# Another order of the calls on every engine of an attention and mixture-of-experts kernel

**Profiler page.** One profiled execution on the slowest core, in us unless ns is written; L12 is line 12 of the kernel. 1 busy time (PEld: TensorE's weight loads), 2 busy tenths in 40 slices (PEclk: granted clock), 3 DMA queues, 4 the chain that ended last, 5 costly groups with the idle time before them and its releaser, 6 DMA issues. The chain is left out here.

```text
span 109.1 us, 2616 instructions; the slowest of 8 cores (108.4 to 109.2 us)
## 1 busy us (share of the span) xinstructions
PE 100.0 (92%) x932; PEld 82.7 (76%) x932; DVE 78.4 (72%) x188; ACT 62.4 (57%) x123; POOL 60.4 (55%) x70
## 2 busy tenths in 40 slices
PE   6999599998899988999998979999989999999990
PEld 6999478787688867879877638778677888888870
DVE  5546998786998669697898852899991766979111
ACT  0434717976477688799586255965566283546020
POOL 5370742689999898795910477074748185404000
PEclk9999999999999999999999999999999999999999
DMA  2536028144187879000000000000000000030003
GB/s 63 108 80 119 6 73 190 51 121 87 33 173 194 195 170 293 18 0 6 0 0 6 0 3 0 0 0 0 0 6 0 0 0 0 0 96 0 0 0 96
DMA packets 7844, 5.96 MB, mean 55 GB/s; under 512 B 1073, under 2 KB 7065, under 8 KB 7833
## 3 DMA queue, kind: packets, MB, share of 16 engines
q1 hardware_dynamic: 7236, 5.47, 20.1%
q10 hardware_dynamic: 597, 0.35, 1.7%
HBM read 3.08 MB, written 0.52 MB: 33 GB/s over the span
## 5 line engine op out<-in xcount | busy, mean ns | idle before, releaser
L467 POOL TENSOR_TENSOR hid_lo<-hid,hid_hi 128x512 fp32r<-128x512 f32 x14 | 18.1, 1303 | 21.6 <-ACT hid_hi L592 21.6
L333 POOL TENSOR_TENSOR kz<-qk_in,mask_s 112x1232 fp32r<-112x1232 f32 x7 | 15.7, 2261 | 4.6 <-DMA qk_in<-qk_part 4.6
L539 ACT ACTIVATE pT<-exp_ps 128x512 f32<-128x512 f32 (+1 forms) x24 | 13.4, 593 | 3.9 <-PE exp_ps L884 3.9
L669 DVE TENSOR_REDUCE mx<-score_ps 128x8 f32<-128x616 f32 x16 | 12.8, 798 | 1.9 <-PE score_ps L863 1.3
L592 ACT CAST hid_hi<-hid 128x512 fp32r<-128x512 f32 x16 | 9.9, 620 | 6.6 <-DVE hid L750 4.1
L884 PE MATMUL exp_ps<-qk_in,kz 112*128 112x128 f32 (+1 forms) x96 | 12.4, 265 | 0.0
L884 PEld LDWEIGHTS exp_ps<-qk_in,kz 112*128 112x128 f32 (+1 forms) x96 | 10.4, 169 | 2.2 <-issue 1.2
L675 DVE RECIPROCAL rden<-pv_ps 128x128 f32<-128x128 f32 x8 | 7.6, 954 | 4.4 <-PE pv_ps L899 4.4
L863 PE MATMUL score_ps<-kz,qk_in 96*128 96x308 f32 x32 | 8.3, 340 | 2.6 <-DVE qk_in L635 1.5
L779 PE MATMUL score_ps<-warm_s 128*128 128x128 f32 x34 | 7.5, 396 | 1.0 <-POOL warm_s L409 1.0
L779 PEld LDWEIGHTS score_ps<-warm_s 128*128 128x128 f32 x34 | 6.8, 298 | 1.1 <-POOL warm_s L409 1.0
(11 more groups left out here) (177 smaller groups left out, 261.5 us busy)
## 6 DMA issues: line engine op xcount, KB each, us to landing
qk_in<-qk_part SPq DMA_DIRECT2D x9, 128.0 KB, 3.3
qk_in<-qk_part SPq DMA_DIRECT2D x9, 77.0 KB, 2.9
win_f<-in_win SPq DMA_DIRECT2D x2, 288.0 KB, 4.3
vin_f<-in_vin SPq DMA_DIRECT2D x2, 288.0 KB, 5.7
wout_f<-in_wout SPq DMA_DIRECT2D x2, 288.0 KB, 6.0
x_s<-in_x SPq DMA_DIRECT2D x2, 128.0 KB, 2.7
x_s<-in_x SPq DMA_DIRECT2D x1, 256.0 KB, 4.5
out<-win_f SPq DMA_DIRECT2D x1, 256.0 KB, 2.3
```

The source lines that it names most:

```text
L333: return eng.tensor_tensor(kz[:, n % 4, :, :].rearrange("p u (l k) -> p u l k", l=QUART), qk_in[:, j, :, 2 * TOK + KEYS * i:2 * TOK + KEYS ...
L467: pool.tensor_tensor(hid_lo[:, s, :], hid[:, s, :], hid_hi[:, s, :].bitcast(F32), ALU.subtract).then_inc(pool_lo_ok, 1)
L539: act.activation(pT[rows, n % 2, 4 * c:4 * c + 4, :], exp_bank(i)[rows, :].rearrange("p (t q) -> p t q", t=4), ACT.Exp, scale=SCALE).then_ ...
L669: dve.tensor_reduce(mx[:, n, 8 * h:8 * h + 8].rearrange("p (u l) -> p u l", u=2), score_ps.rearrange("p (u c) -> p u c", u=2)[:, :, 0:QUAR ...
```

**Old kernel.**

| | before |
|---|---|
| time, median of 3 runs | 111.21 us |
| profiled execution, its own time | 111.17 us |
| its span (first to last instruction, slowest core) | 109.2 us |
| busy: TensorE / VectorE / ScalarE / GpSimd | 99.7 / 78.5 / 62.5 / 60.3 us |
| TensorE busy, 0 to 20 us | 17.40 us |
| TensorE busy, 20 to 80 us | 56.26 us |
| TensorE busy, 80 to 100 us | 20.00 us |
| TensorE busy, 100 to 109.2 us | 6.03 us |

**Reference program.**

```python
x = x + xattn(layernorm(x), ctx)      # ctx: 77 keys; 16 heads of 8; biases on q, k, v and out
    # q = n @ w_q + b_q; k, v = ctx @ w_kv + b_kv
    # softmax(q k^T / sqrt(8)) v, then @ w_out + b_out
x = x + ffn(layernorm(x))
    # g = sigmoid(n @ gate_w.T); top 4 of 16 experts, weights normalised to sum 1
    # routed = sum_e weight_e * (silu(n @ win_e) * (n @ vin_e)) @ wout_e   (hidden 64)
    # shared = (silu(n @ ws_in) * (n @ vs_in)) @ ws_out                    (hidden 128)
```

**Change tried.** The four strings are changed and nothing else: the calls of each engine are the same ones in another order, but for one more `warm` call on TensorE (18 instead of 17). Buffers, waits and tiles stay. On TensorE `turn_q:0` and `project_q_direct:0` go behind two `project_v` calls; `project_k:1` goes ahead of `score:0`; towards the end `hidden:17` goes ahead of `down:10`. VectorE takes `low_q_direct:0` ahead of `values:0`, and both `times_value:16` and `times_value:17` ahead of `low:14`. On GpSimd few calls swap places.

```diff
 PE_ORDER = """
 warm:0 warm:1 warm:2 warm:3 warm:4 warm:5 warm:6 warm:7 warm:8
-warm:9 turn_k:0 warm:10 warm:11 warm:12 project_k:0 project_k_direct:0 warm:13 turn_q:0
-warm:14 warm:15 warm:16 project_v:0 project_q_direct:0 project_q:0 project_v:1 turn_k:1 score:0
-project_k:1 project_v:2 score:1 project_v:3 turn_max:0 score:2 output_bias:0 shifted:0 shifted:1
-turn_q:1 score:3 shifted:2 turn_k:2 project_q:1 turn_max:1 attend:0 shifted:3 shifted:4
-project_v:4 shifted:5 project_k:2 project_out:0 attend:1 turn_q:2 project_v:5 score:4 project_q:2
-turn_k:3 score:5 project_out:1 project_v:6 turn_q:3 project_k:3 turn_max:2 score:6 project_q:3
...
-spread_comb:8 turn_comb:1 hidden:9 down:4 hidden:10 hidden:11 spread_comb:9 spread_comb:10 down:5
-down:6 down:7 spread_comb:11 hidden:12 hidden:13 spread_comb:12 hidden:14 spread_comb:13 down:8
-spread_comb:14 hidden:15 turn_sum:8 spread_comb:15 hidden:16 down:9 spread_comb:16 down:10 down:11
-hidden:17 down_tokens:16 down:12 down:13 down:14 down:15 down_tokens:17 turn_sum:17
+warm:9 turn_k:0 warm:10 warm:11 warm:12 project_k:0 project_k_direct:0 warm:13 warm:14
+warm:15 warm:16 warm:17 project_v:0 project_v:1 turn_q:0 project_q_direct:0 project_q:0 turn_k:1
+project_k:1 score:0 turn_q:1 project_v:2 project_q:1 score:1 project_v:3 output_bias:0 turn_max:0
+score:2 turn_k:2 shifted:0 shifted:1 project_k:2 score:3 shifted:2 project_v:4 turn_max:1
+attend:0 shifted:3 shifted:4 score:4 project_v:5 project_out:0 shifted:5 score:5 turn_q:2
+turn_k:3 attend:1 project_q:2 project_k:3 turn_max:2 score:6 project_v:6 shifted:6 shifted:7
...
+down:3 spread_comb:8 down:4 down:5 turn_comb:1 hidden:9 hidden:10 spread_comb:9 hidden:11
+spread_comb:10 down:6 spread_comb:11 hidden:12 down:7 hidden:13 spread_comb:12 down:8 spread_comb:13
+hidden:14 turn_sum:8 spread_comb:14 hidden:15 hidden:16 spread_comb:15 down:9 spread_comb:16 hidden:17
+down:10 down:11 down:12 down:13 down_tokens:16 down:14 down:15 down_tokens:17 turn_sum:17
 """

 ACT_ORDER = """
-turned_k:0 high_k:0 high_k_direct:0 turned_q:0 high_q_direct:0 high_q:0 turned_k:1 high_k:1 maxima:0
-norm1:2 norm1:3 expo:0 expo:1 turned_q:1 expo:2 turned_k:2 maxima:1 high_q:1
+turned_k:0 high_k:0 high_k_direct:0 turned_q:0 high_q_direct:0 high_q:0 turned_k:1 norm1:2 norm1:3
+high_k:1 turned_q:1 high_q:1 maxima:0 turned_k:2 expo:0 expo:1 high_k:2 expo:2
...
 """

 DVE_ORDER = """
-preset:0 stats1:0 stats1:1 mean1:0 mean1:1 norm1:0 norm1:1 low_k:0 low_k_direct:0
-bias_rows:0 keys:0 values:0 stats1:2 low_q_direct:0 mean1:2 low_q:0 stats1:3 maximum:0
-mean1:3 values:1 maximum:1 values:2 values:3 maximum:2 low_k:1 output_bias:0 maximum:3
+preset:0 stats1:0 stats1:1 mean1:0 mean1:1 norm1:0 norm1:1 low_k_direct:0 stats1:2
+stats1:3 mean1:2 mean1:3 bias_rows:0 low_k:0 keys:0 low_q_direct:0 low_q:0 values:0
+maximum:0 low_k:1 values:1 values:2 maximum:1 low_q:1 values:3 maximum:2 output_bias:0
...
-weigh:16 times_value:16 low:14 low:15 times_value:17 residual2:17
+weigh:16 times_value:16 times_value:17 low:14 low:15 residual2:17
 """

 POOL_ORDER = """
-preset_pool:0 scale1:0 preset_comb:0 keys:1 scale1:1 with_bias:0 scale1:2 scale1:3 keys:2
-with_bias:1 keys:3 keys:4 keys:5 scale2:0 keys:6 keys:7 ffn_in_low:0 split_low:0
-scale2:1 split_low:1 split_low:2 ffn_in_low:1 scale2:2 low:0 scale2:3 ffn_in_low:2 low:1
+preset_pool:0 scale1:0 preset_comb:0 scale1:1 keys:1 with_bias:0 keys:2 scale1:2 scale1:3
+keys:3 keys:4 keys:5 with_bias:1 scale2:0 keys:6 keys:7 ffn_in_low:0 split_low:0
+scale2:1 split_low:1 split_low:2 scale2:2 ffn_in_low:1 low:0 scale2:3 ffn_in_low:2 low:1
 ffn_in_low:3 low:2 low:3 low:4 low:5 low:6 low:7 low:8 low:9
 low:10 low:11 low:12 low:13
 """
```

More of the change, by code:

```diff
@@ L74 @@
-shifted:23 project_out:6 turn_comb:0 attend:7 hidden:1 project_out:7 down:0 turn_ffn:2 spread_comb:1
-hidden:2 turn_ffn:3 hidden:3 gate:1 spread_comb:2 hidden:4 down:1 spread_comb:3 hidden:5
-spread_comb:4 spread_comb:5 hidden:6 down:2 spread_comb:6 hidden:7 hidden:8 spread_comb:7 down:3
-spread_comb:8 turn_comb:1 hidden:9 down:4 hidden:10 hidden:11 spread_comb:9 spread_comb:10 down:5
-down:6 down:7 spread_comb:11 hidden:12 hidden:13 spread_comb:12 hidden:14 spread_comb:13 down:8
-spread_comb:14 hidden:15 turn_sum:8 spread_comb:15 hidden:16 down:9 spread_comb:16 down:10 down:11
@@ new lines @@
+turn_k:3 attend:1 project_q:2 project_k:3 turn_max:2 score:6 project_v:6 shifted:6 shifted:7
+score:7 project_out:1 shifted:8 project_v:7 turn_q:3 attend:2 turn_max:3 project_q:3 score:8
+shifted:9 shifted:10 score:9 shifted:11 project_out:2 score:10 turn_max:4 attend:3 turn_ffn:0
+shifted:12 shifted:13 score:11 project_out:3 shifted:14 score:12 turn_max:5 score:13 attend:4
+shifted:15 shifted:16 score:14 shifted:17 project_out:4 turn_max:6 score:15 attend:5 shifted:18
+turn_ffn:1 shifted:19 shifted:20 project_out:5 gate:0 turn_max:7 attend:6 shifted:21 shifted:22
@@ new lines @@
+hidden:0 project_out:6 shifted:23 turn_comb:0 attend:7 hidden:1 project_out:7 down:0 turn_ffn:2
+spread_comb:1 hidden:2 turn_ffn:3 hidden:3 gate:1 spread_comb:2 hidden:4 down:1 spread_comb:3
+hidden:5 spread_comb:4 spread_comb:5 hidden:6 down:2 spread_comb:6 hidden:7 hidden:8 spread_comb:7
+down:3 spread_comb:8 down:4 down:5 turn_comb:1 hidden:9 hidden:10 spread_comb:9 hidden:11
+spread_comb:10 down:6 spread_comb:11 hidden:12 down:7 hidden:13 spread_comb:12 down:8 spread_comb:13
+hidden:14 turn_sum:8 spread_comb:14 hidden:15 hidden:16 spread_comb:15 down:9 spread_comb:16 hidden:17
@@ L81 @@
+down:10 down:11 down:12 down:13 down_tokens:16 down:14 down:15 down_tokens:17 turn_sum:17
 """
 ACT_ORDER = """
-turned_k:0 high_k:0 high_k_direct:0 turned_q:0 high_q_direct:0 high_q:0 turned_k:1 high_k:1 maxima:0
-norm1:2 norm1:3 expo:0 expo:1 turned_q:1 expo:2 turned_k:2 maxima:1 high_q:1
-expo:3 expo:4 norm1:4 expo:5 high_k:2 norm1:5 norm1:6 norm1:7 turned_q:2
-high_q:2 turned_k:3 turned_q:3 maxima:2 high_k:3 high_q:3 expo:6 expo:7 expo:8
-maxima:3 norm2:0 expo:9 expo:10 norm2:1 expo:11 maxima:4 ffn_in:0 split_high:0
@@ L89 @@
-expo:12 expo:13 expo:14 maxima:5 split_high:1 expo:15 expo:16 norm2:2 expo:17
+turned_k:0 high_k:0 high_k_direct:0 turned_q:0 high_q_direct:0 high_q:0 turned_k:1 norm1:2 norm1:3
+high_k:1 turned_q:1 high_q:1 maxima:0 turned_k:2 expo:0 expo:1 high_k:2 expo:2
+maxima:1 expo:3 expo:4 norm1:4 norm1:5 expo:5 turned_q:2 norm1:6 norm1:7
+turned_k:3 high_q:2 maxima:2 high_k:3 expo:6 expo:7 expo:8 turned_q:3 maxima:3
+high_q:3 expo:9 expo:10 norm2:0 expo:11 norm2:1 maxima:4 ffn_in:0 expo:12
+expo:13 split_high:0 expo:14 maxima:5 split_high:1 expo:15 expo:16 norm2:2 expo:17
@@ L90 @@
 maxima:6 norm2:3 split_high:2 expo:18 ffn_in:1 expo:19 expo:20 gate_exp:0 maxima:7
-expo:21 expo:22 tanh:0 norm2:4 expo:23 norm2:5 comb_turned:0 round_hidden:0 tanh:1
+norm2:4 expo:21 expo:22 norm2:5 tanh:0 expo:23 comb_turned:0 round_hidden:0 tanh:1
 ffn_in:2 norm2:6 norm2:7 round_hidden:1 tanh:2 ffn_in:3 gate_exp:1 silu:3 silu:4
-round_hidden:2 silu:5 round_hidden:3 silu:6 round_hidden:4 silu:7 round_hidden:5 silu:8 round_hidden:6
-comb_turned:1 silu:9 round_hidden:7 round_hidden:8 silu:10 silu:11 round_hidden:9 round_hidden:10 silu:12
@@ L95 @@
-round_hidden:11 silu:13 silu:14 round_hidden:12 group_sum:8 silu:15 silu:16 round_hidden:13 round_hidden:14
-round_hidden:15 silu:17 group_sum:17
+round_hidden:2 silu:5 round_hidden:3 silu:6 round_hidden:4 round_hidden:5 silu:7 silu:8 comb_turned:1
+round_hidden:6 silu:9 round_hidden:7 round_hidden:8 silu:10 silu:11 round_hidden:9 round_hidden:10 silu:12
+round_hidden:11 silu:13 group_sum:8 round_hidden:12 silu:14 silu:15 silu:16 round_hidden:13 silu:17
+round_hidden:14 round_hidden:15 group_sum:17
@@ L97 @@
 """
 DVE_ORDER = """
-preset:0 stats1:0 stats1:1 mean1:0 mean1:1 norm1:0 norm1:1 low_k:0 low_k_direct:0
-bias_rows:0 keys:0 values:0 stats1:2 low_q_direct:0 mean1:2 low_q:0 stats1:3 maximum:0
-mean1:3 values:1 maximum:1 values:2 values:3 maximum:2 low_k:1 output_bias:0 maximum:3
-stats1:4 stats1:5 mean1:4 mean1:5 stats1:6 stats1:7 mean1:6 mean1:7 low_q:1
-one_over:0 normalise:0 values:4 residual1:0 stats2:0 mean2:0 low_k:2 one_over:1 values:5
-maximum:4 normalise:1 low_q:2 maximum:5 residual1:1 values:6 stats2:1 maximum:6 low_k:3
@@ L106 @@
-low_q:3 mean2:1 maximum:7 values:7 maximum:8 one_over:2 normalise:2 maximum:9 residual1:2
+preset:0 stats1:0 stats1:1 mean1:0 mean1:1 norm1:0 norm1:1 low_k_direct:0 stats1:2
+stats1:3 mean1:2 mean1:3 bias_rows:0 low_k:0 keys:0 low_q_direct:0 low_q:0 values:0
+maximum:0 low_k:1 values:1 values:2 maximum:1 low_q:1 values:3 maximum:2 output_bias:0
+stats1:4 stats1:5 stats1:6 stats1:7 maximum:3 mean1:4 mean1:5 mean1:6 mean1:7
+low_k:2 values:4 one_over:0 normalise:0 maximum:4 values:5 residual1:0 maximum:5 stats2:0
@@ L107 @@
+mean2:0 one_over:1 low_q:2 maximum:6 normalise:1 low_k:3 values:6 residual1:1 maximum:7
+stats2:1 values:7 mean2:1 one_over:2 maximum:8 low_q:3 normalise:2 maximum:9 residual1:2
```

(20 more changed lines are left out.)

**Forecast.** TensorE was taken to bound the kernel, full from 80 to 100 us, so only its earlier idle time could be won. 111.21 + 1.7 (early chain) - 1.8 (later gaps closed) gave 111.1 us, range 109.6 to 112.9.

**After the run.** Change in run time: +2.6%.

| | before | changed |
|---|---|---|
| time, median | 111.29 us | 115.1 us (four runs: 113.21 to 115.59) |
| ratio, 95% interval | | 1.0258 (1.0212 to 1.0305) |
| profiled execution, its own time | 111.17 us | 115.59 us |
| its span | 109.2 us | 113.8 us |
| median of the spans of all cores in all runs | 108.8 us | 110.5 us |

Slower by 2.6%. The ratio leaves out the two runs with the most uneven cores (115.55 and 115.59 us, the profiled one among them), so it is smaller than the two medians suggest. The last two lines of the table count every core of every run, those of the kernel before over all 29 runs whose cores were recorded beside these and the later kernels. In the traces a core with one fall of the clock has a mean of about 0.985; under 0.975 lie those with two falls or a long one.

What follows compares the result with a forecast made beforehand.

Steps and rivals of the forecast that it cites:

- TensorE bounds the kernel and is full from 80 to 100 us: TensorE busy 10.00 of 10.00 us from 80 to 90 us and so on to 100; no order shortens that.
- The early chain gets longer: Ahead of score:0: project_q_direct starts 2.0 us later, project_k:1 moved ahead gives back 0.3 us, net loss 1.7 us.
- The price of a warm call: Ahead of turn_q:0: a warm call is two matmuls of 0.22 us, so four warm calls take 1.76 us.
- The idle time that goes with the lower clock: From 10 to 20 us, granted clock 0.83: the idle time stays, so no gain from the clock was expected.
- 1.8 of the 3.7 us of later gaps: TensorE's idle time between 20 and 80 us, 3.7 us in all: 1.8 us taken as closed, about cancelling the early loss.
- The strongest way to slower: Later gaps, paced by VectorE and ScalarE, stay and the second query spread adds 0.6: 113.5 us; slower by over 2%: 0.14.
- the second spread: The second query spread, held back by the same 2.0 us as the direct queries, adds another 0.6 us.
- The range: Predicted time of the whole kernel: 109.6 to 112.9 us around 111.1 us, with 0.73 for within 2%.

**Why the prediction was wrong.**

The main cause, outright: the new order makes TensorE wait at 43 to 45 us on every core, for which no closed gap pays, and on single cores its clock falls behind these waits. `score:13` now stands right behind `score:12`, with only `turn_max:5` between them; both write the one score buffer, and a score call waits for VectorE's maximum of the scores before. TensorE waits 0.39 and 0.87 us within 2 us. The stretch from `turn_max:5` to `turn_max:7`, with the same calls in both orders, took 8.86 us before and 10.18 changed on core 0, where the clock stayed at 1.00. On the three of eight cores where it fell, it took 11.8, 11.8 and 14.3 us (on the last, 0.77 and 0.72 of full speed from 40 to 60 us); that core took 113.8 us, the typical one 110.3.

This move alone in the old kernel gave 115.73 us (113.81 to 115.86; ratio 1.0387, 1.0321 to 1.0453) and a median core span of 110.35 us against 108.8. With matmuls of zeros in the wait and no other edit the falls went (none on eight cores of the trace, against three; 0 of 32 core executions with a mean clock under 0.975, against 8 of 40), the time was 113.51 us, and the median core span stayed, at 110.3. So the wait costs about 1.3 us on every core, and the falls cost the slowest core something on top: 1.5 us in that stretch for one fall, 4.1 us for the long one.

The second cause is early. `turn_q:0` behind two projections delays the scores of sequence 0 by 1.1 us on core 0 (13.44 to 14.58). Alone in the old kernel this move made 111.16 us into 113.48 (ratio 1.0233, 1.0179 to 1.0287) and the median core span 108.8 into 110.6 us. Putting it back in the changed kernel took 115.1 us to 113.0 (ratio 1.0165 against 1.0258). The two moves alone cost 2.3 and 3.9%, the whole change 2.6%, as its other moves give some back: at `turn_max:5` core 0 was only 0.56 us behind the old kernel.

Point by point:

- *TensorE bounds the kernel and is full from 80 to 100 us.* Right: 10.00 of 10.00 us busy from 80 to 90 in both.
- *The early chain gets longer.* Right in mechanism. The size was 2.0 us for the start of the direct queries and 1.7 us net; measured were 1.3 us (9.66 to 10.96) and, for score:0, 1.1 us. The price of a warm call was too high (0.44 us from the group's mean; back to back, six of these matmuls took 0.67 us on core 0, that is 0.22 a call). This made the forecast loss larger, so it does not explain why the forecast was too fast.
- *The idle time that goes with the lower clock is still there, so nothing changes in the clock.* Wrong. Early, the clock fell on two of eight cores before and on all eight after, in the profiled executions. On core 0 the granted clock of 10 to 20 us went from 1.00 to 0.83. The row that the prediction read was of a core that had the fall already. Late, it fell on three of eight cores and on none before, and nothing of the kind was in the forecast.
- *1.8 of the 3.7 us of later gaps close, which cancels the loss.* This is the step that failed. Gaps did close at first: on core 0 TensorE was busy 0.64 us longer from 20 to 30 us, and of the 1.1 us lost at `score:0` half was left at `turn_max:5` (43.87 against 43.31). Then the new late wait lost 1.3 us, more than all that had been won, and at `turn_max:7` the kernel was 1.88 us behind (54.05 against 52.17). From 70 to 80 us 0.40 us more came back, and the span ended 1.3 us longer on this core. The 1.8 us was taken without placing one gap. In the order of calls two score calls stand with only `turn_max:5` between them, and a score call waits for a 0.80 us VectorE maximum. That could be read.
- *The strongest way to slower: later gaps stay and the second spread adds 0.6 us, 113.5 us.* The measured median of 115.1 us lay beyond it, by another way: not by the spread (on core 0 `turn_max:2`, the maxima of the first sequence that needs it, began at 30.15 us, before at 30.44), but by the new late wait and the clock of single cores.
- *The range, 109.6 to 112.9 us.* Too narrow above: it was worked out for a typical core. The typical core span rose by 1.7 us (108.8 to 110.5), which added to 111.2 is 112.9, the upper end. The time is that of the slowest of eight.

The Trainium skill, "TensorE: Matmul & The Clock Gate", section "A second HAM failure mode: psum-queue depth-cycling", tells of a matmul kernel that cycles through PSUM banks, where TensorE idles so often for short moments between groups that its clock goes down and up again. The traces show the same outcome from another kind of short wait: here one score buffer is waited for, 0.39 and 0.87 us, and the granted clock fell behind it on three of eight cores. The page's section "What's actually happening" puts it that activity is what releases the throttle. The zeros agree: they add nothing to the result, and with them the late stretch stayed at 2.4 GHz, a granted clock of 1.00, on all eight cores of each of three traces.

Open: no single edit brought the changed kernel back to 111.2 us. With `turn_q:0` back and zeros in the late waits the computing ended at 106.8 us at the latest, as in the kernel before, but the time was 111.47 to 113.74 us. Slow last stores on single cores (4.0 against 2.4 us) are seen in the trace of that kernel, and so are waits of VectorE for the last tokens' load, of up to 2.1 us, which the old order does not have; the cores with the longest of them were some 1.5 us behind the others at `turn_max:5`. How they share the rest was not settled: a kernel with the calls that need the loads moved back as well brought in a wait of 1.09 us of its own and took 114.77 us. Nor is it known why the kernel with only `turn_q:0` moved lay 2.2 to 2.9 us over the span of its slowest core, the old one 1.75 to 2.1.

**What to carry to other kernels.**

When calls are reordered on several engines, read in the diff which two calls of the same buffer now stand next to each other, and price the consumer between them: it is a wait on every core, however full the engine was (here 1.3 us). On the engine that bounds the kernel such a wait may cost more, as its clock may halve behind it (here another 1.5 to 4.1 us on single cores), and in a kernel on eight cores one such core is enough. Look at the clock of every core of several runs, the kernel before included, before saying that the clock won't change, and give the upper end of a range to the slowest core.

**What the runs showed of the hardware.**

- The late falls of the granted clock came at the same waits, but not on every core: on 3 of 8 in the changed kernel's trace (0.83 over ten microseconds on two of them, 0.77 and 0.72 over twenty on the third), and on 3 of 8 in each of the traces of the old kernel with the late move alone and of the changed kernel with `turn_q:0` put back. Three kernels with zeros in these waits had no late fall in the traces of 24 cores, and no mean clock under 0.975 in 96 core executions. A fourth, which had a new wait of about 1.1 us at 21 us, had one late fall in its trace and 4 of 32 core executions under 0.975.
- An early fall (0.83 from 10 to 20 us) cost a core less than a late one. Cores of the kernel before with a fall (clock 0.984) took 109.1 and 109.2 us, those without 108.4 to 109.1; TensorE has a wait of 1.4 us there anyway, which may be why. Late, in a dense stretch, cores with a fall took 111.7 to 112.0 us where the others took 109.9 to 110.6.
- The kernel before is not free of such cores: 5 of its 29 runs took 112.7 to 113.3 us, each with one core of 110.9 to 111.4 us at a mean clock of 0.985. None of them was traced, so where the clock fell there is not known.
- Behind VectorE's last instruction, where only the last store is left, 2.8 to 4.6 us went by on 10 of 32 cores in the four traces of kernels with added matmuls of zeros, and 2.3 to 2.6 us on all 56 cores of the other seven traces. Its cause is open.
